# Expert activations and second expert weights as high and low fp16 parts for three of four blocks, with more buffers and a new step order

**Trace summary.** How to read it: one execution, slowest core, us unless ns; L and a number is a source line. 1 busy time by engine, 2 the same in 40 slices (tenths; PEclk the granted TensorE clock), 3 DMA queues, 4 the chain that set the end, 5 groups by cost and what they waited for, 6 DMA issues and landing times.

```text
span 187.5 us, 4745 instructions; the slowest of 8 cores (183.0 to 187.5 us)
## 1 busy us (share of the span) xinstructions
PE 171.9 (92%) x1917; PEld 115.4 (62%) x1917; DVE 139.8 (75%) x288; ACT 101.6 (54%) x168; POOL 82.1 (44%) x130
## 2 busy tenths in 40 slices
PE   8649899969989999988999999999999999999993
PEld 5436444334334544445544545568889999999992
DVE  7669999996696788899999997774476315722494
ACT  3213166765786685878848688889770360422000
POOL 2196935442400430416834466467003832816642
PEclk9979999995795899999999999999999999999999
DMA  5711020205200052201301101220000000000012
GB/s 97 206 48 45 0 85 26 73 7 145 57 4 2 1 143 57 87 1 32 112 4 57 34 19 47 52 60 0 5 0 3 0 0 3 0 0 3 0 30 84
DMA packets 12088, 7.66 MB, mean 41 GB/s; under 512 B 1953, under 2 KB 11938, under 8 KB 12066
## 3 DMA queue, kind: packets, MB, share of 16 engines
q1 hardware_dynamic: 11778, 7.02, 13.3%
q10 hardware_dynamic: 288, 0.33, 1.0%
HBM read 3.61 MB, written 0.52 MB: 22 GB/s over the span
## 4 chain that ended last, share of the span: by engine, by line
PE 63%; DVE 27%; DMA 3%; ACT 3%; issue 2%; POOLq 0%; POOL 0%; ACTq 0%; DVEq 0%
PE psum L509 17%; PE psum L676 13%; PE psum L627 11%; DVE mx L782 8%; DVE mx L785 6%; PE psum L611 5%; PE psum L583 5%; PE psum L587 3%; DMA pt<-in_w_a 3%; PE psum L514 3%; PE psum L646 2%; ACT pt L486 2%; DVE z L713 2%; PE psum L636 2%; DVE rot L764 1%
## 5 line engine op out<-in xcount | busy, mean ns | idle before, releaser
L486 ACT ACTIVATE pt<-psum 128x1024 f32<-128x1024 f32 (+1 forms) x64 | 56.8, 915 | 12.1 <-PE psum L611 11.7
L782 DVE TENSOR_REDUCE mx<-psum 128x4 bf16<-128x1024 f32 x32 | 37.8, 1220 | 4.9 <-PE psum L583 4.7
L627 PE MATMUL psum<-pt,v 128*32 128x256 f32 (+1 forms) x512 | 32.5, 375 | 0.1
L785 DVE TENSOR_REDUCE mx<-psum 128x6 bf16<-128x768 f32 x32 | 29.7, 953 | 3.8 <-PE psum L587 3.7
L417 POOL TENSOR_TENSOR rstd<-ve,halfc 128x2 f32<-128x2 f32 (+1 forms) x11 | 9.2, 835 | 49.1 <-DVE ve L805 32.3
L676 PE MATMUL psum<-w2s,hid 128*128 128x128 f32 x256 | 29.3, 275 | 0.0
L407 POOL TENSOR_SCALAR_AFFINE_SELECT pt<-pt 128x512 f32<-128x512 f32 x32 | 21.5, 682 | 17.9 <-ACT pt L486 17.3
L676 PEld LDWEIGHTS psum<-w2s,hid 128*128 128x128 f32 x256 | 28.9, 192 | 0.0
L583 PE MATMUL psum<-qk 31*128 31x256 f16 (+1 forms) x256 | 22.8, 265 | 2.1 <-DVE mx L782 1.0
L502 ACT ACTIVATE hid<-psum 128x1024 f32<-128x1024 f32 x16 | 16.3, 1025 | 14.5 <-PE psum L509 14.5
L611 PE MATMUL psum<-qk 32*128 32x256 f16 (+1 forms) x256 | 21.7, 272 | 1.3 <-DVE mx L782 0.7
(11 more groups left out here) (110 smaller groups left out, 223.1 us busy)
## 6 DMA issues: line engine op xcount, KB each, us to landing
qk<-qs SPq DMA_DIRECT2D x24, 128.0 KB, 2.2
tmp<-in_w SPq DMA_DIRECT2D x8, 128.0 KB, 3.1
w2s<-in_w SPq DMA_DIRECT2D x8, 128.0 KB, 2.6
xin<-in_x SPq DMA_DIRECT2D x4, 128.0 KB, 5.1
out<-z SPq DMA_DIRECT2D x3, 128.0 KB, 1.9
ropes<-in_rope SPq DMA_DIRECT2D x1, 256.0 KB, 4.9
qk<-mt SPq DMA_DIRECT2D x16, 4.0 KB
pt<-in_w_a ACTq DMA_DIRECT2D x1, 192.0 KB, 5.3
```

The costliest lines, as they stand in the source:

```text
L486: act.activation(pt[pt_at[at] % PT_SLOTS][:, :, 0:n], src, ACT.Exp, scale=SCALE).then_inc(a_free, 1)
L627: last = pe.matmul(ps[32 * j:32 * j + 32, start:T], v[u][:, kt, 2 * (J * (q // 2) + j) + q % 2, :], probs, start=kt == 0 and q % 2 == 0, s ...
L782: dve.tensor_reduce(mx[u][:, 1:3, heads], ps[:, :].rearrange("p (h t n) -> p t h n", t=TILES, h=2), AX.X, ALU.max).then_inc(d_free, 1)
L785: dve.tensor_reduce(mx[u][:, :, heads], blocks, AX.X, ALU.max).then_inc(d_free, 1)
```

**Old kernel.**

| | before |
|---|---|
| median of three runs | 188.13 us |
| the profiled execution | 189.22 us |
| its span, slowest core (7) | 187.5 us |
| spans of the eight cores | 183.0 to 187.5 us |
| TensorE busy | 171.9 us (92%) |
| VectorE busy | 139.8 us (75%) |
| ScalarE busy | 101.6 us (54%) |
| GpSimd busy | 82.1 us (44%) |
| TensorE in the chain that ended last | 63% |
| VectorE in that chain | 27% |

**Computes.**

```python
h = jax.nn.gelu(jnp.einsum('nc,ecf->enf', xf, w1e), approximate=False)
y_all = jnp.einsum('enf,efc->nec', h, w2e)
y_sel = jnp.take_along_axis(y_all, sel[:, :, None], axis=1)
y = (y_sel * rw[:, :, None]).sum(axis=1)
```

**Modification.** Of the four blocks of hidden values of a unit, blocks 0 to 2 (12 of 16 groups) are now held as a high fp16 part and a low fp16 part, and so are their second weights, which are first multiplied by 64; the gates are divided by 64. Each of their products in `down` is three fp16 products (high by high, low by high, high by low). Block 3 stays in fp32 and is multiplied in fp32. ScalarE computes the gelu of a split block twice, once into fp32 and once into fp16, and GpSimd (block 0 of units 0 to 2) or VectorE (all the others) subtracts the two for the low part. The second weights are scaled, rounded and subtracted once, on GpSimd and ScalarE, in the new step `W split 4` during stage B. There are four buffers of gated products instead of two. In stage A the transfers of the packed queries and keys that need only high parts are issued before the low parts are made. ORDER is a different list throughout (its text is left out here); among else, `M down 0 0` now stands after `M up 1 0`, where it stood after `M up 1 3`.

```diff
-        w2s = sb("w2s", [P, NF, C])
+        w2s = sb("w2s", [P, 2, NS, C], f16)
+        w2x = sb("w2x", [P, NF - NS, C])
...
-        hid = each("hid", [P, NF, T], n=2)
-        tmp = each("tmp", [P, E, C], n=2)
+        hid = each("hid", [P, 2, NS, T], f16, n=2)
+        hid_x = each("hid_x", [P, UPS, T], n=2)
+        hid_f = each("hid_f", [P, UPS, T], n=WHOLE)
+        tmp = each("tmp", [P, E, C], n=GATED)
...
+                if at == ("W", "split", 4):
+
+                    pool.wait_ge(loaded["w2"], loads_of["w2"])
+                    for i in range(2):
+                        n = (w2_parts[i].stop - w2_parts[i].start)
+                        pool.tensor_scalar(w2_f[i][:, 0:n], w2_f[i][:, 0:n], W2_SCALE, 0.0, ALU.mult, ALU.add).then_inc(w2_scaled, 1)
+                    pool.tensor_scalar(w2x[:, :, :], w2_f[1][:, NS - NF // 2:NF // 2], W2_SCALE, 0.0, ALU.mult, ALU.add).then_inc(w2_split, 1)
+                    for i in range(2):
+                        n = (w2_parts[i].stop - w2_parts[i].start)
+                        pool.wait_ge(w2_high, i + 1)
+                        pool.tensor_tensor(w2s[:, 1, w2_parts[i], :], w2_f[i][:, 0:n], w2s[:, 0, w2_parts[i], :], ALU.subtract).then_inc(w2_split, 1)
...
                 if step == "up":
                     c = args[1]
+                    n = SPLIT_UPS * u + c
                     src = ps[:, :].rearrange("p (c n) -> p c n", c=UPS)
-                    act.activation(hid[u % 2][:, UPS * c:UPS * (c + 1), :], src, ACT.Gelu).then_inc(a_free, 1)
+                    if c == SPLIT_UPS:
+                        act.activation(hid_x[u % 2][:, :, :], src, ACT.Gelu).then_inc(a_free, 1)
+                    else:
+                        if n >= WHOLE:
+
+                            act.wait_ge(*low_made("M", "up", (n - WHOLE) // SPLIT_UPS, (n - WHOLE) % SPLIT_UPS))
+                        act.activation(hid_f[n % WHOLE][:, :, :], src, ACT.Gelu)
+                        act.activation(hid[u % 2][:, 0, UPS * c:UPS * (c + 1), :], src, ACT.Gelu).then_inc(a_free, 1)
...
-                            last = pe.matmul(ps[:, n * C:(n + 1) * C], hid[u % 2][:, f, i * P:(i + 1) * P], w2s[:, f, :], start=k == 0, stop=k == 1)
+                            if f < NS:
+                                last = three(ps[:, n * C:(n + 1) * C], lambda a: hid[u % 2][:, a, f, i * P:(i + 1) * P], lambda b: w2s[:, b, f, :],
+                                             start=k == 0, stop=k == 1)
+                            else:
+                                if (i, f) == (0, NS):
+                                    pe.wait_ge(a_free, a_done("M", "up", u, SPLIT_UPS))
+                                last = pe.matmul(ps[:, n * C:(n + 1) * C], hid_x[u % 2][:, f - NS, i * P:(i + 1) * P], w2x[:, f - NS, :],
+                                                 start=k == 0, stop=k == 1)
...
+                if step == "up" and at in vector_lows:
+
+                    c = args[1]
+                    dve.wait_ge(a_free, a_done(*at))
+                    chunk = slice(UPS * c, UPS * (c + 1))
+                    dve.tensor_tensor(hid[u % 2][:, 1, chunk, :], hid_f[(SPLIT_UPS * u + c) % WHOLE][:, :, :], hid[u % 2][:, 0, chunk, :], ALU.subtract).then_inc(vector_low, 1)
...
-                    if k >= 2:
-
-                        dve.wait_ge(summed, k - 1)
+                    if k >= GATED:
+
+                        dve.wait_ge(summed, k - GATED + 1)
```

More of the change, by code:

```diff
@@ L26 @@
 MSCALE = 64.0
+W2_SCALE = 64.0
 MASKED = 60000.0
@@ L39 @@
 ORDER = """
[L40 to L69, removed]
@@ L70 @@
-M up 2 2 | M up 2 3 | M logits 3 | M lean 3 | M down 1 0 | M down 1 1 | M route 2 | M up 3 0 | W load 9 | M route 3
-M up 3 1 | M up 3 2 | M down 2 0 | M up 3 3 | M down 2 1 | M down 3 0 | M out 0 | M out 1 | M down 3 1 | M end 0
-M out 2 | M rest 3 | M end 1 | M sum 3 0 | M end 2 | M sum 3 1 | M close 3 0 | M close 3 1 | W busy 7
+A pack 0 | W load 0 | W split 0 | A split 0 | W vals 0 | W busy 0 | A in 0 | W split 1 | W vals 1 | W busy 1
+A qk 0 0 | A qk 0 1 | W load 1 | A in 1 | A in 2 | A split 1 | W vals 2 | A in 3 | W busy 2 | A qk 1 0 | W split 2
@@ new lines @@
+A qk 1 1 | W bias 0 | A max 0 0 | A max 0 1 | W load 2 | W busy 3 | A max 0 2 | A v 0 | A max 0 3 | A qk 2 0 | A v 1
+A qk 2 1 | A pack 1 | A mt 0 0 | A max 0 4 | A xpb 0 | W busy 4 | W load 3 | A max 0 5 | W busy 5 | A exp 0 0
+W load 4 | A max 0 6 | W busy 6 | A exp 0 1 | W load 5 | A max 0 7 | A exp 0 2 | A max 1 0 | A qk 3 0 | A mt 0 1
+A v 2 | A max 1 1 | A qk 3 1 | A exp 0 3 | A xpb 1 | A exp 0 4 | A max 1 2 | A split 2 | A pv 0 0 | A pack 2
+A max 1 3 | A exp 0 5 | A max 1 4 | A pv 0 1 | A mt 1 0 | A exp 0 6 | A xpb 2 | A max 1 5 | A max 1 6 | A exp 0 7
@@ new lines @@
+A max 1 7 | A pv 0 2 | A exp 1 0 | A max 2 0 | A pv 0 3 | A mt 1 1 | A max 2 1 | A exp 1 1 | A pack 3 | A split 3
+A exp 1 2 | A ut 0 | A max 2 2 | A ot 0 | A exp 1 3 | A max 2 3 | A proj 0 | A exp 1 4 | A pv 1 0 | A mt 2 0
+A max 2 4 | A exp 1 5 | A pv 1 1 | A exp 1 6 | A z 0 | A max 2 5 | A exp 1 7 | A max 2 6 | A pv 1 2 | A exp 2 0
+A max 2 7 | A pv 1 3 | A exp 2 1 | A max 3 0 | W vals 3 | A ut 1 | A mt 2 1 | A v 3 | A exp 2 2 | A max 3 1 | B in 0
+A ot 1 | A exp 2 3 | A max 3 2 | A exp 2 4 | A max 3 3 | B qk 0 | A exp 2 5 | A proj 1 | B v 0 | A mt 3 0 | A pv 2 0
@@ new lines @@
+A exp 2 6 | B pack 0 | W load 6 | A max 3 4 | A exp 2 7 | A pv 2 1 | A z 1 | A exp 3 0 | W load 7 | A max 3 5
+A max 3 6 | A pv 2 2 | W load 8 | A exp 3 1 | A max 3 7 | B in 1 | A pv 2 3 | A exp 3 2 | B max 0 0 | B max 0 1
+A mt 3 1 | A ut 2 | B max 0 2 | B qk 1 | A exp 3 3 | A pv 3 0 | A ot 2 | A xpb 3 | B max 0 3 | W load 9 | A exp 3 4
+A exp 3 5 | A proj 2 | B pack 1 | A pv 3 1 | B max 0 4 | A exp 3 6 | A exp 3 7 | A pv 3 2 | A z 2 | B mt 0 0
+B max 0 5 | B max 0 6 | B in 2 | A pv 3 3 | B max 0 7 | B max 1 0 | A ut 3 | W split 3 | B mt 0 1 | B exp 0 0
@@ new lines @@
+A ot 3 | B exp 0 1 | B qk 2 | B exp 0 2 | B exp 0 3 | B max 1 1 | A proj 3 | B exp 0 4 | B pv 0 0 | B exp 0 5
+B max 1 2 | B max 1 3 | A z 3 | B pv 0 1 | B exp 0 6 | B max 1 4 | B exp 0 7 | B in 3 | B max 1 5 | B max 1 6
+B pack 2 | B qk 3 | B mt 1 0 | B v 1 | B max 1 7 | B v 2 | W split 4 | B pack 3 | B max 2 0 | B max 2 1 | B pv 0 2
+B exp 1 0 | B max 2 2 | B mt 1 1 | B max 2 3 | B pv 0 3 | B exp 1 1 | B max 2 4 | B exp 1 2 | B ut 0 | B v 3
+B exp 1 3 | B max 2 5 | B max 2 6 | B max 2 7 | B mt 2 0 | B ot 0 | B pv 1 0 | B exp 1 4 | B proj 0 | B exp 1 5
@@ new lines @@
+B exp 1 6 | B max 3 0 | B pv 1 1 | B max 3 1 | B exp 1 7 | B max 3 2 | B max 3 3 | B pv 1 2 | B z 0 | B mt 2 1
+B exp 2 0 | B exp 2 1 | B pv 1 3 | B max 3 4 | M in 0 | B exp 2 2 | B max 3 5 | B exp 2 3 | B pv 2 0 | B mt 3 0
+B exp 2 4 | B max 3 6 | B exp 2 5 | B ut 1 | B exp 2 6 | B max 3 7 | B exp 2 7 | B pv 2 1 | B ot 1 | M logits 0
+B exp 3 0 | B mt 3 1 | B exp 3 1 | M rank 0 | B pv 2 2 | B pv 2 3 | B exp 3 2 | B proj 1 | B ut 2 | M lean 0 | B z 1
+B exp 3 3 | B exp 3 4 | B exp 3 5 | M route 0 | B pv 3 0 | B ot 2 | B exp 3 6 | B exp 3 7 | M up 0 0 | B proj 2
@@ new lines @@
+M up 0 1 | B z 2 | M up 0 2 | B pv 3 1 | B pv 3 2 | M in 1 | B pv 3 3 | M up 0 3 | B ut 3 | M rank 1 | M logits 1
+M in 2 | B ot 3 | M lean 1 | M up 1 0 | B proj 3 | M rank 2 | B z 3 | M logits 2 | M down 0 0 | M up 1 1
+M down 0 1 | M in 3 | M up 1 2 | M up 1 3 | M rank 3 | M logits 3 | M up 2 0 | M up 2 1 | M route 1 | M up 2 2
+M lean 2 | M up 2 3 | M lean 3 | M down 1 0 | M route 2 | M down 1 1 | M up 3 0 | M up 3 1 | M down 2 0 | M up 3 2
+M down 2 1 | M route 3 | M up 3 3 | M out 0 | M down 3 0 | M down 3 1 | M out 1 | M end 0 | M out 2 | M end 1
@@ L73 @@
+M rest 3 | M sum 3 0 | M end 2 | M sum 3 1 | M close 3 0 | M close 3 1 | W busy 7
 """
@@ L86 @@
 BUSY_PRODUCTS = 6
+SPLIT_UPS = 3
+NS = SPLIT_UPS * NF // UPS
+WHOLE = 3
+GATED = 4
 def banks_of(step):
@@ L148, in program @@
     d_at, a_at, pt_at, first_bank, before = places(steps)
+    split_ups = [x for x in steps if x[1] == "up" and x[3] < SPLIT_UPS]
+    vector_lows = {x for x in split_ups if x[2] == UNITS - 1 or x[3] > 0}
     x_v = x.rearrange("(n t p) c -> n p t c", t=TILES, p=P)
@@ L220, in program @@
         wa_f, wb_f = early[:, 0:5, :], early[:, 5:8, :]
-        w1_f = [x[:, :, :].rearrange("p e c -> p (e c)") for x in tmp]
+        w1_f = [x[:, :, :].rearrange("p a n -> p (a n)") for x in hid_f[0:2]]
+        w2_f = [x[:, :, :] for x in tmp[0:2]]
         lg = each("lg", [P, TILES, E])
@@ L243, in program @@
         high_w = sem("high_w")
+        w2_scaled, w2_high, w2_split = sem("w2_scaled"), sem("w2_high"), sem("w2_split")
+        pool_low, vector_low = sem("pool_low"), sem("vector_low")
         hi_done = {s: sem(f"hi_done_{s}") for s in "ABM"}
         qk_hi = sem("qk_hi")
+        highs = [sem("highs_q"), sem("highs_k")]
         parted = [sem("parted_q"), sem("parted_k")]
@@ L272, in program @@
         W_PIECES = 4
+        w2_parts = (slice(0, NF // 2), slice(NF // 2, NS))
         ACT_LOADS = (
@@ L286, in program @@
```

(58 more changed lines are left out.)

**Forecast.** TensorE was taken to set the pace in the expert stage, at full clock. From 188.1 us, 5.2 less for products, 2.5 more for stalls and weight split, and 0.5 less for packing and order gave 184.9 us, range 182.3 to 188.0.

**After the run.** Change in run time: -1.6%.

The changed kernel takes 185.58 us (median of 19 runs) against 188.34 us for the kernel before (median of 19). The ratio is 0.9836, with a 95% interval of 0.9811 to 0.9861: 1.6% faster, which is 3.1 us of 188.34. (The medians lie 2.8 us apart; the ratio leaves disturbed runs out.)

What follows compares the result with a forecast made beforehand.

Steps and rivals of the forecast that it cites:

- 5.2 us less of products: Expert stage, TensorE: 96 fp32 products of 0.223 us each become three fp16 products taking 0.169 us, 5.2 us less.
- All of it on the path: Expert stage, about 126 to 176 us: waits run through TensorE's products almost alone, so the whole 5.2 us counts.
- 1.5 to 2 us of waits for the low parts: Between 120 and 130 us: unit 0's doubled gelus queue before needed exponentials, and first low parts come late; 1.5 to 2 us.
- Half a microsecond for the split of the second weights: Stage B: some 6 us of GpSimd and 2 us of ScalarE, mostly hidden, charged at half a microsecond.
- Half a microsecond back from packing and order: Stage A: the earlier packing and the new order may return half a microsecond.
- The tail stays: After the last product: the last 11 us, a chain of VectorE and GpSimd, remain.
- That the terms add up: Whole kernel: savings, added costs and returned time sum as 188.1 - 5.2 + 2.5 - 0.5 = 184.9 us.
- The way to 190 us: Expert stage: ScalarE holds PSUM banks, subtractions delay low parts, TensorE stalls some 1.8 us a unit; slower by over 0.5%: 0.14.

**Why the forecast was right in its sum, and where its steps missed.**

The forecast was 184.9 us (182.3 to 188.0) for a measured 185.58 us. The main cause is the one that it named: 96 second products a core went from one fp32 product of 0.223 us to three fp16 products of 0.056 us each, on the engine that sets the pace of the expert stage. With everything that makes low parts of hidden values taken away, the kernel took 182.92 us. With the same list of steps and fp32 products it took 189.66 us. On two cores of equal clock these two kernels lie 6.4 us apart: 5.0 us are the products, and 1.2 us is a wait for the gelu of the fourth block, which the changed kernel asks for only in front of that block's own products. The making of the low parts takes some 2.7 us back (3.15 us by the median spans of cores whose mean clock was 0.987 or more).

That the sum came within 0.7 us is in part luck. It put 2 us of waits where 2.7 us were lost, and counted on half a microsecond from order and packing that did not come; on the other side it charged half a microsecond for the second weights that nothing shows. Above all it gave no reason why the split needs the new list, and the same split with the old list took 194.45 us.

- **5.2 us less of products.** Right. A tile takes 2.95 us where it took 3.58 us, and 8 x 0.63 = 5.0 us. The Trainium skill says on the page FP8 and Floating Point Precision (TensorE Precision Notes) that a true fp32 product is four passes; by an estimate from that page three passes in place of four would make 0.75, and the rows have 0.169 / 0.223 = 0.76. On the page TensorE: Matmul & The Clock Gate (Weight-path perf modes) it says that the fast weight load is on for 128 weights that are not fp32; the trace agrees, with 98 ns for a weight load in fp16 and 192 ns in fp32, and neither kept the products waiting.
- **All of it on the path.** Right: with the low parts left out, TensorE was busy for all of the stretch from 140 to 170 us, as it was before and in the changed kernel, and against the same list with fp32 products the time fell by 189.66 - 182.92 = 6.7 us, more than the products alone.
- **1.5 to 2 us of waits for the low parts.** Too small. Leaving the subtractions out gave 1.5 us, leaving the fp32 gelu out as well gave 1.15 us more, 2.7 us in all. The place was right (between 120 and 131 us), but not what waits: the forecast had gelus queue before exponentials that TensorE needs, and on core 3 the last exponential ended at 121.54 us, before the first gelu. TensorE waited 0.97 us for a copy on ScalarE that stood behind the six gelus of unit 0, and 1.25 us for an input (xs) behind a VectorE subtraction. Three more things were left out of the term. GpSimd's subtraction took 2.14 us, where at most 1.47 us had been put for any, and stands before another unit's rstd in the queue of an engine that works in order, and that rstd itself took 1.69 us, where another took 0.76 us, because a VectorE subtraction was running. And after the waits the granted clock fell on five of eight cores, which cost each of them 1.0 us, in a stretch where it had fallen on none before.
- **Half a microsecond for the split of the second weights.** It cost nothing that can be seen. Core 7 of the kernel without low parts, which has this split, and core 7 of the kernel with the new list and fp32 products, which does not, reach the same transposes at 98.02 and 97.97 us, just after it, and the first product of the expert stage at 118.8 and 118.7 us.
- **Half a microsecond back from packing and order.** Not borne out. With the new list, the earlier packing and four buffers alone the kernel took 189.66 us, ratio to before 1.0173 (0.9986 to 1.0359). TensorE was idle for 1.28 us between 115 and 150 us, where it was 0.14 us before, and later for 1.20 us more before the last fp32 products (cores 0, 2, 4, 5 and 7 alike).
- **The tail stays.** Right. From the start of the last record of a second product to the end it is 183.6 - 175.5 = 8.1 us on core 3 before and 180.9 - 172.8 = 8.1 us after.
- **That the terms add up.** This is the step that failed, though the sum hid it. The forecast added up a price for the split and a gain for the order as if neither hung on the other. The split with the old list, the old packing and two buffers took 194.45 us, 6 us slower than before (ratio 1.0415, 1.0229 to 1.0602), and the new list without the split gained nothing, yet together they gain 3.1 us. The list is not a term of half a microsecond. It is what makes the split pay: with the old list TensorE was idle for 5.1 to 5.5 us between 115 and 150 us, 3.55 us of it at once for an input behind two subtractions, with the new one for 2.9 to 3.1 us.
- **The way to 190 us: stalls of 1.8 us in every unit, because ScalarE needs 7.2 us for four blocks and TensorE 5.2.** It did not come. Beside the 5.2 us TensorE has two tiles of 2.95 us in each unit, 11.1 us in all, and between 140 and 170 us of the changed kernel it was never idle. The waits are where attention ends and the expert stage begins.

What stays open is which steps of the list matter most. Putting the expert stage's steps back in their old sequence within the new list took 193.5 us, but this also added two table loads of 1.28 us; the new sequence of these steps within the old list took 199.77 us, but put an expert sum of 3.8 us before a normalisation, under lowered clocks. The share of the packing and of the four buffers was not taken apart either, nor was the later wait for the fourth block tried with fp32 products.

**What to carry to other kernels.**

Where TensorE is the pace and products are fp32, three fp16 products of high and low parts pay by 0.054 us for each 128 by 128 by 128, but only what is left after the low parts are made counts, and they are made on engines that walk through the same list of steps in order. Cost each helper by what stands behind it in its engine's queue, not by its share of busy time. When a change brings work and a new order together, time the work in the old order and the order without the work before giving either a share of the result.

**What was not expected of the hardware.**

After two waits of about 1 us on TensorE, 0.96 and 1.25 us with 0.6 us of products between them, the granted clock fell on some cores and not on others of the same execution. Five of eight fell in the changed kernel, with 2.9 to 3.1 us of idle time between 115 and 150 us, two of eight without the subtractions, with 2.24 us, and none with 1.28 or 0.14 us. But in the split with the old list and the new sequence of the expert stage two cores kept the full clock with 6.8 and 7.7 us. Why one core of the same program falls and its neighbour doesn't was not found.

On core 3 the same subtraction of 128 by 1024 values took 2.13 us at the least on GpSimd and 1.21 us at the least on VectorE, a ratio of 1.8. The Trainium skill, on the page Trainium Architecture — The Big Picture (The five engines, in one table), calls GpSimd's elementwise work two times slower than VectorE's, which the trace nearly bears out.

The two engines held each other up. GpSimd's records on core 3 of the changed kernel:

```profile
126.98 1.69 POOL L460 TENSOR_TENSOR rstd<-ve,halfc 128x2 f32<-128x2 f32 x1
...
135.90 2.13 POOL L440 TENSOR_TENSOR hid<-hid_f,hid 128x1024 f16<-128x1024 f32 x1 [6.53 <-ACT lg L541]
137.99 0.76 POOL L460 TENSOR_TENSOR rstd<-ve,halfc 128x2 f32<-128x2 f32 x1
```

and VectorE's:

```profile
126.66 1.44 DVE L905 TENSOR_TENSOR hid<-hid_f,hid 128x1024 f16<-128x1024 f32 x1 [2.90 <-ACT hid L558]
...
131.95 0.28 DVE L884 TENSOR_TENSOR ahead<-lg 128x128 f32<-128x128 f32 x1
...
135.95 2.23 DVE L884 TENSOR_TENSOR ahead<-lg 128x128 f32<-128x128 f32 x1
```

An operation of 0.28 us on VectorE took 2.23 us when it began 0.05 us after GpSimd's subtraction, and ended 0.15 us after that one did. The rstd of 0.76 us on GpSimd took 1.69 us when it began within a subtraction of VectorE. The Trainium skill, on the page SBUF — State Buffer (SBUF: two separate sides), says that a VectorE operation with two SBUF inputs and a GpSimd operation share one pair of ports as an exclusive lock, held for the whole instruction, and that the second blocks; these rows agree. So a subtraction on one of the two engines can hold up the other.

A table load took 1.28 us at each place, and in the run with two more of them the gelu began 0.02 us behind its load. The Trainium skill, on the page ScalarE: Activation LUTs (What ACT_TABLE_LOAD costs), gives about 1283 ns for the load, which agrees, and some 1380 ns more for a drain, which no row here shows: the exponentials before it ended at 120.72 us and the load began at 120.73 us, so that the switch took 1.3 us here.
